# A routed expert stage: the square moves from GpSimd to ScalarE

## The diff under test

ScalarE now takes r itself and makes both the f32 square h and the f16 square hh, each with a Square activation. GpSimd keeps only hl = h - hh, in the order of the groups, and issues the sends and adds behind each hl, spread over 32 steps and no longer over 33. The semaphore for h is gone; r's buffer is released by ScalarE's two squares, and h's buffer by hl.

```diff
--- before.py
+++ after.py
@@ -1197,8 +1197,8 @@
         px = [pb(f"px{k}", [P, 2 * CH], f16, ph) for k in range(2)]
         z = [pb(f"z{k}", [P, CH], f32, ph) for k in range(2)]
         o = [[pb(f"o{n}{k}", [P, 2 * D], f32, ph) for k in range(2)] for n in range(2)]
-        (s_tr, s_xd, s_xa, s_wt, s_wc, s_z, s_r, s_h, s_hi, s_lo, s_dn, s_ye, s_x0, s_x1, s_x2, s_y0, s_y1, s_y2) = S = sems(
-            ph, "e_tr", "e_xd", "e_xa", "e_wt", "e_wc", "e_z", "e_r", "e_h", "e_hi", "e_lo", "e_dn", "e_ye",
+        (s_tr, s_xd, s_xa, s_wt, s_wc, s_z, s_r, s_hi, s_lo, s_dn, s_ye, s_x0, s_x1, s_x2, s_y0, s_y1, s_y2) = S = sems(
+            ph, "e_tr", "e_xd", "e_xa", "e_wt", "e_wc", "e_z", "e_r", "e_hi", "e_lo", "e_dn", "e_ye",
             "e_x0", "e_x1", "e_x2", "e_y0", "e_y1", "e_y2")
         s_x, s_y = [s_x0, s_x1, s_x2], [s_y0, s_y1, s_y2]
         s_acc, = sems(ph, "e_acc")
@@ -1284,10 +1284,12 @@
                         nc.scalar.activation(xt_[g % 2][:, 2:4, :], px[1][:, :].rearrange("p (q t) -> p q t", t=CH), ACT.Copy).then_inc(s_xa, 1)
                     if 1 <= s <= GROUPS:
                         d = s - 1
-                        act.wait_ge(s_h, d + 1)
+                        act.wait_ge(s_r, d + 1)
                         if d >= NB:
+                            act.wait_ge(s_lo, d - NB + 1)
                             act.wait_ge(s_dn, d - NB + 1)
-                        nc.scalar.activation(hh[d % NB][:, :], h[d % NB][:, :], ACT.Copy).then_inc(s_hi, 1)
+                        nc.scalar.activation(h[d % NB][:, :], r[d % NB][:, :], ACT.Square).then_inc(s_hi, 1)
+                        nc.scalar.activation(hh[d % NB][:, :], r[d % NB][:, :], ACT.Square).then_inc(s_hi, 1)
                     if s >= SKEW + 1:
                         d = s - SKEW - 1
                         act.wait_ge(s_dn, d + 1)
@@ -1317,20 +1319,12 @@
                                                  bass.IndirectOffsetOnAxis(slot[final % 2][:, i, k:k + 1], 0),
                                                  compute_op=ALU.add).then_inc(s_added[t], 16)
 
-                for s in range(GROUPS + 1):
-                    if s < GROUPS:
-                        pool.wait_ge(s_r, s + 1)
-                        if s >= NB:
-                            pool.wait_ge(s_lo, s - NB + 1)
-                            pool.wait_ge(s_hi, s - NB + 1)
-                        nc.gpsimd.tensor_tensor(h[s % NB][:, :], r[s % NB][:, :], r[s % NB][:, :], ALU.mult).then_inc(s_h, 1)
-                    if s >= 1:
-                        d = s - 1
-                        pool.wait_ge(s_hi, d + 1)
-                        if d >= NB:
-                            pool.wait_ge(s_dn, d - NB + 1)
-                        nc.gpsimd.tensor_tensor(hl[d % NB][:, :], h[d % NB][:, :], hh[d % NB][:, :], ALU.subtract).then_inc(s_lo, 1)
-                    for n in range(SENDS * s // (GROUPS + 1), SENDS * (s + 1) // (GROUPS + 1)):
+                for d in range(GROUPS):
+                    pool.wait_ge(s_hi, 2 * (d + 1))
+                    if d >= NB:
+                        pool.wait_ge(s_dn, d - NB + 1)
+                    nc.gpsimd.tensor_tensor(hl[d % NB][:, :], h[d % NB][:, :], hh[d % NB][:, :], ALU.subtract).then_inc(s_lo, 1)
+                    for n in range(SENDS * d // GROUPS, SENDS * (d + 1) // GROUPS):
                         if sends:
                             send(n)
                         if adds:
@@ -1369,7 +1363,7 @@
                         d = s - 1
                         dve.wait_ge(s_z, d + 1)
                         if d >= NB:
-                            dve.wait_ge(s_h, d - NB + 1)
+                            dve.wait_ge(s_hi, 2 * (d - NB + 1))
                         nc.vector.tensor_scalar(r[d % NB][:, :], z[d % 2][:, :], 0.0, H_SCALE ** 0.5 / W_UP, ALU.max, ALU.mult).then_inc(s_r, 1)
                     for n in range((s + 1) * TPC, min(s + 2, GROUPS) * TPC):
                         weights(n)
```

## The program it belongs to

```python
x = layernorm(x + attention(x))                  # x: (4, 2048, 256) f32
def _ffn(x):                                     # one batch of 2048 rows at a time in the kernel
    topk_idx, topk_w = _router(x, gate_w, e_bias)          # 6 of 32 experts for each row
    combine = zeros((T, 32)).at[arange(T)[:, None], topk_idx].add(topk_w)
    h = square(relu(einsum('th,eih->tei', x, up_w)))       # 128 inner values for each expert
    h = h * combine[:, :, None]
    moe_out = einsum('tei,ehi->th', h, down_w)
    shared = square(relu(x @ shared_up_w.T)) @ shared_down_w.T
    return moe_out + shared
out = layernorm(x + _ffn(x))
```

## The kernel as it stood

| | |
|---|---|
| time, median of 3 | 3629.24 us (3626.36 to 3630.48) |
| the profiled execution: its time, its span | 3634.83 us, 3632.6 us |
| granted TensorE clock, mean | 0.855 |
| busy: PE, DVE, ACT, POOL | 2669.8, 2562.0, 1834.7, 1963.0 us |
| POOL h (L1326), 128 times | 159.9 us, 1249 ns each |
| ACT waits for h at hh (L1290) | 370.8 us |
| PE waits for hl at o (L1272) | 188.1 us |
| DVE wt copies (L1350), 512 times | 434.6 us, 867 ns each, 0.43 us where GpSimd is idle |
| ACT xt (L1284), each | 1.04 us |
| one ACT_TABLE_LOAD, 14 in all | 1283 ns |

### Its profile

The page is one execution under the profiler, slowest core; times in us unless marked ns, Lnnn a source line. Parts: engine busy times, 40 slices in busy tenths (PEclk is TensorE's granted clock), DMA queues, the critical chain, the costliest instruction groups (busy, mean ns, idle before and its releaser), DMA issues. The chain is left out here.

```text
span 3632.6 us, 66525 instructions
## 1 busy us (share of the span) xinstructions
PE 2669.8 (73%) x23052; PEld 1299.4 (36%) x23052; DVE 2562.0 (71%) x5727; ACT 1834.7 (51%) x2933; POOL 1963.0 (54%) x1911
## 2 busy tenths in 40 slices
PE   5999987599997866699987767489898666466300
PEld 3222334322232565322232566322232455355200
DVE  6889845788993587889883578788884559577400
ACT  3467673346776345447665346446666335333200
POOL 5233345522324634435578535434578568599687
PEclk8689898768998999779897899778999899798755
DMA  1323333100001367111244367211144458688655
GB/s 63 118 105 114 131 133 136 52 24 32 37 33 43 131 208 207 53 43 73 62 58 61 128 193 213 88 47 64 58 62 59 140 166 263 222 190 200 167 76 82
DMA packets 251198, 393.62 MB, mean 108 GB/s; under 512 B 20976, under 2 KB 219888, under 8 KB 247792
## 3 DMA queue, kind: packets, MB, share of 16 engines
q1 hardware_dynamic: 173488, 263.50, 22.1%
q0 software_dynamic: 77376, 125.88, 15.5%
HBM read 201.08 MB, written 187.70 MB: 107 GB/s over the span
## 5 line engine op out<-in xcount | busy, mean ns | idle before, releaser
L777 DVE TENSOR_REDUCE mxp<-mx 128x1 f32<-128x512 f32 (+3 forms) x2560 | 1392.6, 604 | 232.5 <-PE mx L574 112.5
L680 ACT ACTIVATE pt<-sc 128x1024 f32<-128x1024 f32 (+3 forms) x1280 | 1096.4, 894 | 642.7 <-PE sc L600 636.9
L574 PE MATMUL mx<-ks,qs 48*128 48x512 f16 (+3 forms) x2560 | 842.3, 393 | 87.7 <-DVE mxp L777 56.6
L615 PE MATMUL pv<-pt,vs 128*32 128x512 f32 (+3 forms) x5120 | 662.1, 592 | 57.7 <-POOL pt L750 56.0
L750 POOL TENSOR_SCALAR_AFFINE_SELECT pt<-pt 128x512 f32<-128x512 f32 x256 | 196.4, 768 | 897.5 <-ACT pt L680 896.2
L600 PE MATMUL sc<-qs,ks 50*128 50x512 f16 (+3 forms) x2560 | 630.4, 375 | 46.7 <-ACT pt L680 29.2
L1350 DVE COPY wt<-w_all 128x1024 f16 x512 | 434.6, 867 | 130.4 <-issue 102.0
L574 PEld LDWEIGHTS mx<-ks,qs 48*128 48x128 f16 x2560 | 210.1, 96 | 810.5 <-DVE mxp L777 721.2
L1272 PE MATMUL o<-wt,hh 128*128 128x256 f16 x1024 | 193.6, 291 | 188.1 <-POOL hl L1332 188.1
L736 POOL DMA_INDIRECT acc<-y_slots,slot x192 | 298.6, 1555 | 48.2 <-issue 48.2
L727 POOL DMA_INDIRECT x_slots<-x_row,slot x288 | 278.4, 967 | 73.7 <-issue 73.7
(11 more groups left out here) (164 smaller groups left out, 3818.9 us busy)
## 6 DMA issues: line engine op xcount, KB each, us to landing
attn<-x_slots SPq DMA_DIRECT2D x128, 576.0 KB, 4.9
y_slots<-ys SPq DMA_DIRECT2D x128, 512.0 KB
x_slots<-empty SPq DMA_DIRECT2D x64, 576.0 KB, 4.9
w_all<-w_dram SPq DMA_DIRECT2D x16, 2304.0 KB, 19.8
w_dram<-w_out POOLq DMA_DIRECT2D x12, 768.0 KB, 4.0
xs<-xt SPq DMA_DIRECT2D x16, 512.0 KB, 4.3
xin<-x SPq DMA_DIRECT2D x16, 512.0 KB, 6.0
acc_dram<-x SPq DMA_DIRECT2D x4, 2048.0 KB, 6.2
```

The source lines that it names most:

```text
L574: mm = nc.tensor.matmul(mx[at % NMX][:, 0:w], qs[lo:lo + M_ROW, q0:q0 + P], ks[lo:lo + M_ROW, kcol(c) + c0:kcol(c) + c0 + w], start=True, ...
L615: mm = nc.tensor.matmul(pv[32 * h:32 * h + 32, r:CH], vs[:, QGR[c], j, :], pt[k % NP][:, h, r:CH], start=(j == 0), stop=(k in ends), tile_ ...
L680: nc.scalar.activation(pt[k % NP][:, 2 * pair:2 * pair + 2, r:CH], sc[at % NSC][:, :, 0:CH - r], ACT.Exp, scale=DH ** -0.5).then_inc(s_ex, 1)
L777: nc.vector.reduce_max(mxp[c % 2][:, piece, col:col + 1], mx[at % NMX][:, 0:w], AX.X).then_inc(s_red, 1)
```

## On the chip

Run time went down by 1.7%.

| | before | after |
|---|---|---|
| time, median | 3629.86 us (3626.36 to 3637.15) | 3567.46 us (3562.55 to 3573.61) |
| ratio, 95% interval | | 0.9826 [0.9803, 0.985] |
| span of the profiled execution | 3632.6 us | 3562.6 us |
| granted TensorE clock, mean | 0.855 | 0.854 |

The change takes 62.4 us off, 1.7%; forecast were 105 us (3524), with a range up to 3570.

The account below looks back on a forecast made before the run. VectorE, held up by GpSimd, was taken to bound the first two routed calls, and GpSimd itself the last two. Gains of 48, 27 (sends) and 32 us (adds), together 107 us, gave 3524 us, between 3495 and 3570.

Parts of the forecast that it names:

- 48 us were forecast: First two routed calls: half of VectorE's hold-up by GpSimd goes, 0.75 us x 64 groups, less if TensorE or ScalarE binds first.
- the 1.6 us: First two routed calls: part of the 5.02 us period in which GpSimd's two operations hold up VectorE's weight copies.
- 0.75 us for each of 64 groups: First two routed calls: half of VectorE's 1.6 us hold-up should go with one GpSimd operation gone, 48 us together.
- 27 and 32 us: Third and fourth routed calls, GpSimd full: the sends gain 0.85 us and the adds 1.0 us in each of 32 groups.
- 1.0 us for the square: Calls with sends and adds: h takes about 1.0 us of the 2.1 us left for GpSimd's two elementwise operations.
- 0.15 us off: Call with the sends: 0.85 us a group expected, not h's 1.0, since VectorE is nearly full there too.
- The adds of the last block: Last block, adds alone at 1.85 us each: they keep their time.
- It was said to have room: ScalarE, routed calls: waits 1.9 us a group for h; one more pass of some 0.63 us keeps its work under 4.3 us.
- The rival that Square and Copy would need two table loads a group: ScalarE: two loads of 1.28 us a group make about 6.4 us, kernel about 3700 us; chance of slower 0.05.
- TensorE no longer waits for hl: Routed calls: with the GpSimd, ScalarE, GpSimd round trip removed, TensorE should no longer wait for hl; no separate size given.

## Looking back

### Why the direction was right and the size too large

**The main cause of the outcome.** The change takes one of GpSimd's two elementwise operations away, and that is worth about 1 us a group only where GpSimd's own queue sets the pace: in the routed calls with the sends and with the adds. From the first to the last relu the call with the sends went from 177.5 to 151.0 us and the one with the adds from 223.7 to 194.9 us, 55 us together, of the 70 by which the two profiled executions differ (62 between the medians). The first two calls, from which 48 us were forecast, gave 2.6 and 0.7 us, since a slow register read of VectorE in most groups keeps them at 148 to 151 us, 4.8 to 4.9 us a group, with the change and without it. Without those 48 us the forecast's sum is 59 us or 3570 us, the upper edge of its range; the measured 3567.5 us lie inside by 3 us.

**The step that failed.** The prediction took the 1.6 us by which GpSimd lengthened VectorE's copies as time of the period, and expected half of it back, 0.75 us for each of 64 groups. That GpSimd lengthened the copies is true, and more than half of the hold-up went: the three copies that took 2.89 us in a group are now done 1.7 us after the first of them starts, gaps included, and in 100 us of the first call the copies are busy for 36.2 us in place of 61.2, about 1.2 us less a group. But it was hardly time of the period, as a second wait of about the same length ran beside it: VectorE's idle time ahead of the copies rose from 11.8 to 38.0 us in the same stretch. VectorE's queue reads the expert's number of each tile from SBUF into a register; most reads take 0.31 us, but in the first call 22 of the 32 groups have one over 1.0 us, 16 of them over 1.4. Before, in the group looked at, that read ended at the same time as the held-up copies, and the profile showed only 0.35 us of "issue" ahead of the fourth copy. Now VectorE stands idle for 1.53 us at the same place. With the register reads left out of both kernels, these two calls take 134.6 us each before the change and 113.2 us after it: 21.4 us a call or 0.69 us a group, and the whole kernels are 104 us apart (3611.9 and 3507.5 us) in place of 62. That this is close to the 0.75 us of the forecast is luck in good part: in these two kernels the copies give back only 0.24 us a group, and the larger part, 0.49 us, is VectorE's shorter wait for o, TensorE's multiplication by the down weights, which stands behind hl.

**Who holds the read.** Not GpSimd: with hl cut to one column, 0.37 us in place of 1.33, the slowest read was still 1.66 us and the first call 147.2 us long (148.2 with the whole hl). The row load into attn does, from 0.9 us up: without it the slowest read was 0.92 us and the first call 133.9 us long. Both are single runs; their second calls, 147.6 and 134.2 us (149.5 with the change alone), say the same. The row load is released by VectorE's copies of the scales, 23 of the 24 reads over 0.9 us in the first call end 3.0 to 3.6 us after its issue, and then the last weight copy, the copy of xt and the scales follow. This is a loop of 5.0 us in the group shown; that it closes is read from the timeline, and that both of its parts carry it is shown by the runs that take either away. Leaving out the row loads gave 14.3 us of the 35 us a call that leaving out all reads gave. What holds the remaining reads of about 0.9 us, one in a group, is open, and so is their share of the other 20.7 us.

**The sends and the adds.** Forecast were 27 and 32 us, from GpSimd's full queue with 1.0 us for the square; measured were 26.5 and 28.8 us from the first to the last relu. Three sends went from 6.04 to 5.06 us and three adds from 7.66 to 6.67 us, so 1.0 us a group came off each. For the sends the prediction had taken 0.15 us off since VectorE was nearly full there too; by the sends themselves, which span 191.2 us before and 160.1 after, 31 us came off and the 0.15 was not needed, so that the 26.5 meets the 27 in part by where it is measured. The adds of the last block stayed at about 1.85 us each, as forecast.

**ScalarE.** It was said to have room, and it had. Its two squares take about 632 and 614 ns, it still waits 1.4 to 1.5 us a group for r in the first call, and all its table loads are 14 before and 14 after. The rival that Square and Copy would need two table loads a group, with 3700 us for the kernel, is thereby out.

**TensorE and hl.** The forecast was that TensorE no longer waits for hl. In the first call that is so (24.2 us of idle ahead of o put down to hl before, none now). In the call with the adds it still does, 74.0 us (87.6 before), since GpSimd comes to hl only once its three adds are issued. Over the kernel the wait went from 188 to 81 us.

**What is left.** The two profiled spans differ by 70 us, of which 58.6 lie in the four stretches above. The other 11 us lie between them and ahead of the first call, where the change does little; the timed medians differ by 62 us, and no cause is claimed for the rest.

The Trainium skill's page "SBUF — State Buffer", section "SBUF: two separate sides", says that VectorE and GpSimd arbitrate for a shared pair of ports which one instruction holds exclusively, the one that starts first, and that a DMA can't be slowed by a compute operation nor the other way round. For the copies the runs agree with the first point, in both directions: two copies take 0.91 us with GpSimd idle and 1.64 us beside hl, and with the register reads left out of the kernel before, four copies took 1.42 us while GpSimd's h, which had started after them, took 2.16 us in place of 1.04. The register read is made by VectorE's queue and is no compute operation; it did get shorter, from 1.66 to 0.92 us at the longest, when the row load was taken away.

### What to carry to other kernels

An idle gap of 0.35 us ahead of an instruction can hide a wait of 1.5 us that ran beside a slow instruction before it. A shorter busy time of an engine is no gain where its idle time grows by the same amount. Before a hold-up of an engine is priced, look at what its queue does in the same time (register reads, row by row with their longest duration), and at whether the period is the sum of that engine's work or a loop through a transfer. Where a queue is full without any wait, as GpSimd's with the transfers, an operation taken out of it gives back its whole length (1.0 us a group for the square), until the next loop binds: hl cut to one column took only 0.25 us more off three sends.

### What was not expected of the hardware

- A register read of VectorE's queue from SBUF takes 0.31 us in the median (here 79 reads in 100 us of the first call, minimum 296 ns), but up to 1660 ns within 3.6 us of the issue of a load of 576 KB of rows:

```profile
L1341 DVEq TENSOR_LOAD <-tile_e x79: 296/309/1660, 1300.3 to 1398.5; - x79
```

  With the row loads left out the longest was 917 ns. The Trainium skill's page "DMA: Bandwidth & Descriptors", section "Latency and other measured facts", gives a floor of about 600 ns for a `tensor_load`; the TENSOR_LOAD of this trace takes half of that in the median, and the measurement decides.
- hl of one column took 367 ns in the median and no less than 192, against 1.33 us for 512 columns; it gave only 0.64 us for each group of three adds (6.67 to 6.03 us).
